# Cross-attention and RWKV layer: gate's factor product ahead of the receptance projection, its multiply and add on GpSimd

## What was changed

Gate's factor product moves to between spreads 1 and 2. ScalarE copies its result from PSUM to a new tile, `gate_mix`; GpSimd multiplies that by sx and adds xa, ahead of its loop over t. The multiply on VectorE and the add inside GpSimd's loop are gone. The four tiles of the receptance projection now follow spreads 2, 3, 4 and 5, one each; before, two stood between spreads 1 and 2. Spreads 6 and later keep their order. The sum over heads of r times k (into the bank that held gate's factor product) now waits for ScalarE's copy.

```diff
--- before.py
+++ after.py
@@ -200,6 +200,7 @@
         v32, k32, r32 = place(KT, T), place(KT, T), place(KT, T)
         rk = place(KT, T)
         gate, gate_w, gate_b = place(KT, T), place(KT, T), place(KT, T)
+        gate_mix = place(KT, T)
         z_at = -(-top[0] // 8) * 8
         Z = place(RS, KT, T)
         v2 = pair("v_values", KT, T)
@@ -297,7 +298,7 @@
         dec1_full, dec_tanh, dec2_full, dec_exp, w_done = sems(
             "dec1_full", "decay_tanh", "dec2_full", "decay_exp", "decay_done")
 
-        proj_full = sem("projections_full")
+        proj_full, gate_mixed, gate_lerp = sems("projections_full", "gate_product_kept", "gate_lerp_done")
         v_kept, v_hi, v_lo, k_kept, r_kept, pick_done = sems(
             "v_kept", "v_rounded", "v_rest", "k_kept", "r_kept", "pick_ready")
         vb_full, a_done, scan_done, p_pool, p_dve, y_full, ku_done, rk_done, rk_full, bonus_done = sems(
@@ -641,15 +642,11 @@
 
             spread(0)
             spread(1)
-            project(REC, "Wr", (0, 1))
+            mix_product(GATE)
             spread(2)
-            project(REC, "Wr", (2,))
-            spread(3)
-            project(REC, "Wr", (3,))
-            spread(4)
-            mix_product(GATE)
-            spread(5)
-            spread(6)
+            for m in range(KT):
+                project(REC, "Wr", (m,))
+                spread(3 + m)
             spread(7)
             spread(8)
             collect(0)
@@ -663,7 +660,7 @@
             collect(3)
             pe.wait_ge(rk_done, 1)
 
-            pe.wait_ge(lerp_done, GATE + 1)
+            pe.wait_ge(gate_mixed, 1)
             pe.matmul(PS[:, RK_BANK, 0:N], const("rk_sum"), flat(rk), start=True, stop=True).then_inc(rk_full, 1)
             spread(15)
             collect(4)
@@ -905,6 +902,8 @@
             for m in range(KT):
                 act.activation(rk[:, m, :], PS[:, PROJ_BANK[KEY], m * T:(m + 1) * T], ACT.Copy,
                                scale=col("bonus", m)).then_inc(ku_done, 1)
+            act.wait_ge(mixf_full, GATE + 1)
+            act.copy(gate_mix, bank(MIXF_BANKS[GATE])).then_inc(gate_mixed, 1)
             act.wait_ge(proj_full, 3 * KT)
             act.copy(r32, bank(PROJ_BANK[REC])).then_inc(r_kept, 1)
 
@@ -1141,8 +1140,6 @@
                 if t + 1 < RS:
                     outer(t + 1)
                 scan(t)
-                if t == 4:
-                    interpolate(GATE)
                 if t == 8:
 
                     dve.wait_ge(ku_done, KT)
@@ -1250,10 +1247,13 @@
                 pool.tensor_tensor(fr_w[1][:, k, :], l1_w["fWr"][:, k, :], fr_w[0][:, k, :].bitcast(F32),
                                    ALU.subtract).then_inc(fw_lo, 1)
 
+            pool.wait_ge(gate_mixed, 1)
+            pool.tensor_tensor(lerp[GATE], gate_mix, sx, ALU.mult).then_inc(gate_lerp, 1)
+            pool.wait_ge(gate_lerp, 1)
+            pool.tensor_tensor(xf[GATE], lerp[GATE], xe[:, :, 1:T + 1], ALU.add).then_inc(xf_pool, 1)
+
             pool.wait_ge(r_kept, 1)
             for t in BY_POOL:
-                if t == 5:
-                    mix(GATE)
                 pool.wait_ge(scan_done, t + 1)
                 pool.tensor_tensor(Z[:, t, :, :], Z[:, t, :, :], r32, ALU.mult).then_inc(p_pool, 1)
             for k in range(KT):
```

## The computation

```python
def _forward(x, state, ...):                      # second layer (L1), T=100 tokens, C=512, 32 heads of 16
    xa = _ln(x, ln1_w, ln1_b)
    sx = concat([state[:, 1][:, None], xa[:, :-1]], axis=1) - xa
    t = tanh((xa + sx * maa_x) @ maa_w1).reshape(B, L, 5, -1)
    mw, mk, mv, mr, mg = einsum('blfd,fdc->blfc', t, maa_w2)   # five factor products
    xr = xa + sx * (maa_r + mr)
    xg = xa + sx * (maa_g + mg)                   # likewise xw, xk, xv
    w = exp(-exp(time_decay + tanh(xw @ decay_w1) @ decay_w2))
    r, k, v = xr @ Wr.T, xk @ Wk.T, xv @ Wv.T
    g = silu(xg @ Wg.T)
    def step(s, (k_l, v_l, w_l, r_l)):
        a = k_l[..., :, None] * v_l[..., None, :]
        out = einsum('bhs,bhst->bht', r_l, faaaa * a + s)
        return a + w_l[..., None] * s, out
    y = group_norm(scan(step, s0, (k, v, w, r)))
    x = x + y * g @ Wo.T
    xc = _ln(x, ln2_w, ln2_b)                     # then the channel mix
    rr = sigmoid(xr2 @ fWr.T); kk = square(relu(xk2 @ fWk.T))
    return x + rr * (kk @ fWv.T)
```

## Where the time went without the edit

| | |
|---|---|
| median of 3 runs | 166.88 us |
| lowest, highest | 166.59, 184.12 us |
| profiled execution | 166.06 us |
| its span on the slowest core | 164.3 us (cores 159.4 to 164.3) |
| TensorE (PE) busy | 150.7 us, 92% |
| VectorE (DVE) busy | 101.5 us, 62% |
| ScalarE (ACT) busy | 79.1 us, 48% |
| GpSimd (POOL) busy | 31.7 us, 19% |
| granted TensorE clock, slowest core | 0.979 |

### Its profile

The page is one execution under the profiler, slowest core; times in us unless marked ns, Lnnn a source line. Parts: engine busy times, 40 slices in busy tenths (PEclk is TensorE's granted clock), DMA queues, the critical chain, the costliest instruction groups (busy, mean ns, idle before and its releaser), DMA issues.

```text
span 164.3 us, 2774 instructions; the slowest of 8 cores (159.4 to 164.3 us)
## 1 busy us (share of the span) xinstructions
PE 150.7 (92%) x1055; PEld 124.3 (76%) x1055; DVE 101.5 (62%) x244; ACT 79.1 (48%) x197; POOL 31.7 (19%) x55
## 2 busy tenths in 40 slices
PE   7199975999999998999999979999989999999992
PEld 7099863777878676888988669999947744888981
DVE  0033469963578852767666656645899997436813
ACT  3024229360178565798877677417210390207710
POOL 1000000000005500000000100391199778300000
PEclk9959999599999999999999999999999999999999
DMA  5999999998999610699999991000000000000001
GB/s 84 220 241 211 200 345 258 308 341 293 286 309 347 263 54 0 190 309 308 311 327 305 327 409 62 0 4 2 0 0 4 0 0 0 2 4 0 0 0 50
DMA packets 5281, 26.18 MB, mean 159 GB/s; under 512 B 700, under 2 KB 1768, under 8 KB 3604
## 3 DMA queue, kind: packets, MB, share of 16 engines
q1 hardware_dynamic: 5268, 26.01, 51.9%
HBM read 25.80 MB, written 0.20 MB: 158 GB/s over the span
## 4 chain that ended last, share of the span: by engine, by line
PE 68%; DMA 8%; SPq 6%; DVE 6%; ACT 5%; POOL 4%; issue 2%; DVEq 0%; ACTq 0%
PE PS L578 9%; PE PS L521 9%; DMA arena<-in_v_w 8%; PE PS L362 8%; PE PS L364 7%; PE PS L363 7%; PE PS L432 4%; POOL arena L1258 3%; PE PS L629 3%; PE PS L718 2%; PE PS L638 2%; PE PS L615 2%; PE PS L561 2%; PE PS L469 2%; PE PS L454 2%; SPq L322 2%
## 5 line engine op out<-in xcount | busy, mean ns | idle before, releaser
L778 ACT ACTIVATE arena<-arena 100x461 f32<-100x461 f32 x16 | 10.8, 675 | 15.0 <-DVE arena L986 14.8
L521 PEld LDWEIGHTS PS<-arena 128*128 128x128 f32 x128 | 16.3, 191 | 1.7 <-issue 0.4
L1258 POOL TENSOR_TENSOR arena<-arena 128x400 f32<-128x400 f32 x15 | 15.3, 1036 | 10.1 <-ACT arena L909 7.3
L521 PE MATMUL PS<-arena 128*128 128x100 f32 x128 | 16.2, 273 | 0.2 <-DVE arena L1042 0.2
L578 PE MATMUL PS<-arena 128*128 128x100 f32 x128 | 15.9, 275 | 0.3 <-POOL arena L1245 0.3
L578 PEld LDWEIGHTS PS<-arena 128*128 128x128 f32 x128 | 15.5, 192 | 0.7 <-issue 0.6
L1137 DVE TENSOR_TENSOR_SCAN arena<-PS,arena 128x400 f32<-128x400 f32 x16 | 15.6, 979 | 0.0
L369 PE MATMUL PS<-arena 128*128 128x128 f32 x96 | 14.5, 303 | 1.0 <-POOL h_lo L1210 1.0
L369 PEld LDWEIGHTS PS<-arena 128*128 128x128 f32 x96 | 13.6, 215 | 2.0 <-POOL h_lo L1210 1.0
L1218 POOL TENSOR_TENSOR arena<-arena 100x512 f32<-100x512 f32 x2 | 2.5, 1286 | 50.0 <-DMA arena<-in_mlp_b 50.0
L1055 DVE TENSOR_TENSOR down_w_lo<-arena,down_w_hi 128x512 fp32r<-128x512 f32 x16 | 11.0, 687 | 0.4 <-ACT down_w_hi L834 0.3
(11 more groups left out here) (186 smaller groups left out, 342.5 us busy)
## 6 DMA issues: line engine op xcount, KB each, us to landing
arena<-in_up_w SPq DMA_DIRECT2D x1, 4096.0 KB, 25.2
arena<-in_down_w SPq DMA_DIRECT2D x1, 4096.0 KB, 32.0
arena<-in_mix_w SPq DMA_DIRECT2D x1, 1280.0 KB, 8.7
arena<-in_q_w SPq DMA_DIRECT2D x4, 256.0 KB, 7.5
arena<-in_k_w SPq DMA_DIRECT2D x4, 256.0 KB, 8.4
arena<-in_v_w SPq DMA_DIRECT2D x1, 1024.0 KB, 12.5
arena<-in_out_w SPq DMA_DIRECT2D x1, 1024.0 KB, 20.7
arena<-in_Wv SPq DMA_DIRECT2D x1, 1024.0 KB, 11.8
```

The costliest lines, as they stand in the source:

```text
L521: mm = pe.matmul(PS[:, UP_BANKS + j % 4, 0:T], up_w[:, k, j * P:(j + 1) * P], normed[:, k, :], start=(k == 0), stop=(k == KT - 1))
L778: act.activation(probs[g % 2][0:T, j, :], S[0:T, hd % 4, :], ACT.Exp, scale=-1.0, bias=neg_max[0:T, hd:hd + 1], accum_out=row_sum[0:T, hd: ...
L1258: pool.tensor_tensor(Z[:, t, :, :], Z[:, t, :, :], r32, ALU.mult).then_inc(p_pool, 1)
```

## Expected

The prediction took VectorE's sixteen rounds of outer product and scan as the bound where the change acts. A closed wait of 0.43 us and a removed multiply of 0.47 us sum to 0.9 us: 166.88 - 0.9 gives 166.0 us, range 165.1 to 166.9.

## On the chip

Run time went down by 0.85%.

| | before | after |
|---|---|---|
| median of 18 runs, run side by side | 166.71 us | 165.08 us |
| ratio, 95% interval | | 0.9915, 0.9888 to 0.9942 |
| profiled execution, span of its slowest core | 166.06, 164.3 us | 165.61, 163.8 us |
| TensorE, VectorE, GpSimd busy | 150.7, 101.5, 31.7 us | 150.0, 99.9, 32.5 us |
| from the first outer product to the first add of y | 25.54 us | 24.53 us |

A forecast was written before the change was run, and what follows sets the result against it.

The forecast's parts named there:

- VectorE sets the pace, and 0.43 us of waiting plus 0.47 us of multiply leave it: VectorE's sixteen rounds: the wait before the third outer product closes and gate's multiply leaves, 0.9 us together.
- That TensorE's last stretch begins with a spread released by VectorE, and so moves with it: TensorE without a gap from about 129.76 us to the collects' end at 139.08: moves forward by the same 0.9 us.
- After the change the same engine still leads: Later spreads alternating with one tile: 1.26 us per pair against VectorE's round of 1.36 us, so no new wait there.
- GpSimd starts late and catches up by product 12 or 13: GpSimd's products: begin near 120.1 us instead of 118.65, about 0.5 us behind net, level before the last collects.
- The early collects may stall TensorE: Strongest other side: GpSimd doesn't catch up, collects stall TensorE and delay spreads, 167.5 us; no separate chance given.

## Afterwards

### Why the prediction was right in sign and size, and what it left out

The main cause: the stretch from the first outer product to the first add of y fell from 25.54 to 24.53 us, because VectorE lost 0.51 us of waiting for spread 2 and 0.47 us of gate's multiply, and because gate's add was taken from GpSimd's loop at the same time, so that TensorE could follow. The whole change had a ratio of 0.9915 and, in a second set of runs, 0.9934. The kernel before with only the order of the receptance tiles changed had 1.003 (0.9996 to 1.0065): VectorE's wait was gone, but GpSimd's add, and with it gate's projection, came 0.50 us later. The changed kernel with two receptance tiles ahead of spread 2 as well as gate's product had 1.0046 (1.0013 to 1.0079): the multiply stayed off VectorE, but its wait for spread 2 grew to 1.39 us. Each of the two runs keeps one half of the change and makes something else worse, so they show that no half is enough by itself in that form; what moving the multiply and add would give in the old order of the tiles was not run.

A spread is the pair of matmuls with which TensorE fills one of three banks for one of VectorE's sixteen outer products, so each spread from number 3 on needs the bank of an earlier outer product. TensorE is without a gap from spread 13 on, and spread 13 starts when the later of two is there: VectorE, which must have read the bank, or TensorE, which works through the tiles of gate's projection between the spreads. The seven traces line up like this, and the stretch is the same within 0.06 us on all eight cores of each; here and below, +x us counts from the first outer product:

| kernel | spread 13 starts | who came last | spread 13 to the first add of y | stretch |
|---|---|---|---|---|
| before | 14.83 | VectorE | 10.71 | 25.54 |
| changed | 14.16 | TensorE | 10.37 | 24.53 |
| changed, one multiply more on VectorE | 14.29 | VectorE | 10.71 | 25.00 |
| changed, two multiplies more on VectorE | 14.77 | VectorE | 10.71 | 25.48 |
| changed, two tiles ahead of spread 2 | 15.24 | VectorE | 10.71 | 25.95 |
| before, order alone | 15.29 | TensorE | 10.38 | 25.67 |
| changed, first collects later | 14.25 | TensorE | 10.36 | 24.61 |

Point by point:

- "VectorE sets the pace, and 0.43 us of waiting plus 0.47 us of multiply leave it": right, and shown. One multiply put back on VectorE lengthened the stretch by 0.46 us, a second by 0.48 us. The wait was mis-sized: 0.43 us is the idle time between the end of one record and the start of the next, and in a full row the records overlap (a scan of 0.98 us is followed after 0.90). By starts the wait was 0.51 us. So the sum is 0.98 us, not 0.9, beside 1.01 measured in the stretch.
- "That TensorE's last stretch begins with a spread released by VectorE, and so moves with it": half right, and this is the step that was incomplete. TensorE's work without a gap began one spread earlier than the prediction read it, with spread 13 and not with spread 14, and VectorE did release that spread, at +14.83 us. But TensorE has a path of its own to the same point, which the prediction didn't add up. Gate's projection, four tiles that alternate with spreads 11 to 14, had waited for GpSimd's add until +11.17 us. Its work of 3.62 us up to spread 13 would have brought TensorE there at +14.79, and with the 10.38 us that follow where TensorE doesn't wait, the stretch would be 25.17 us. That is an estimate from these rows; it says that in the kernel before a saving on VectorE alone could give at most 0.37 us. The new order of the tiles makes that path longer still, because GpSimd starts later: with the new order and the add left in GpSimd's loop, VectorE's last product was ready 0.53 us sooner, but then VectorE stood 1.71 us for TensorE, whose gate projection had itself stood 1.30 us for the add and started at +11.67. In the changed kernel GpSimd starts at +6.86 us. With the add still behind five products, which took 6.08 us from the first product to gate's projection in that run, the projection would start at about +12.9 us and the stretch would be about 26.9 us, again an estimate. So taking the add out of the loop was the condition for the gain, and the prediction counted it only as relief for GpSimd. That TensorE's own path became short enough, 24.53 us, was luck as far as the prediction goes.
- "After the change the same engine still leads": only just. TensorE now comes to spread 13 at +14.16 us. VectorE's eleventh outer product starts at +13.19, and in the run with one multiply more the spread followed that product's start by 0.62 us, so VectorE's release would be at about +13.81. A spread that waits costs 0.24 us more than one met busy, and the next 0.10 more, 0.34 together (10.71 against 10.37). 13.81 + 10.71 = 24.52 and 14.16 + 10.37 = 24.53: the two paths are level, which is why one multiply more costs its full 0.46 us and why the prediction's sum by VectorE holds.
- "GpSimd starts late and catches up by product 12 or 13": right. It began at +6.86 us against +5.07 (1.8 us later, forecast 1.5), and its fourteenth product, number 13 when they are counted from 0, was the first that waited for VectorE.
- "The early collects may stall TensorE": this, the forecast's other side, did happen, 0.67 us ahead of collect 0, but it delayed no spread that VectorE needed. Moving the first two collects one spread later removed it and gave nothing (stretch 24.61 us): TensorE then waited 0.52 us for VectorE ahead of spread 9 instead.
- The total: 166.0 us was forecast, 0.9 us less than 166.88. Measured were 165.08 us against 166.71 side by side; by the ratio of 0.9915 the gain is 1.4 us (1.0 to 1.9), and 1.1 us (0.4 to 1.8) in the second set of runs. The raw median lies right at the lower end of the range of 165.1 to 166.9; 0.9915 of 166.88 is 165.5, well inside it. The stretch accounts for 1.0 us. Whether some tenths more come from elsewhere isn't settled: from the first add of y to the end both traces take 22.9 us, and ahead of the first outer product the change touches nothing.

One worry was whether GpSimd, busier beside VectorE now, would slow it. The Trainium skill, page "SBUF — State Buffer", section "🔬 SBUF: two separate sides", says that VectorE and GpSimd exclude each other on a shared pair of ports in certain cases, one of them being a VectorE operation with two SBUF inputs beside a GpSimd operation that reads SBUF. VectorE's outer product and scan each read one operand from PSUM. The trace agrees: beside GpSimd's thirteen products in a row the scan takes 0.98 us as it does without them, and a product is done every 1.00 us.

### What to carry to other kernels

When several engines feed one point of an in-order queue, add up the path of each to that point before crediting a saving on one of them: here the change took 0.98 us from VectorE's path, but TensorE's path over GpSimd's add would have ended only 0.37 us (an estimate) ahead of it. Ask too what a reordering does to the other paths: the one that spared VectorE 0.51 us made the other path 0.50 us longer, and by itself gave nothing. An operation moved off a busy engine also leaves the queue of the engine that waited behind it, and that may be the half of the change that lets the other half count. Read waits in a full row from start to start; the idle column leaves out what overlapping records hide.

### What was not expected of the hardware

A spread (two matmuls of 400 columns) counts 0.39 us in TensorE's chain of work when TensorE comes to it busy and 0.63 or 0.64 us when it has waited for VectorE to free its bank, at a granted clock of 1.00, 2.4 GHz, in the stretch from 128.5 to 139 us of the traces before and after and of the three other kernels in which it waited (one and two multiplies put on VectorE, two tiles put ahead of spread 2). The Trainium skill, page "TensorE: Matmul & The Clock Gate", section "Step-by-step: what each phase is for", explains that back-to-back matmuls hide their draining under the next one's filling and that a single one can't; the traces show the loss only as a sum, 0.24 us, and don't split it.

In the four kernels in which spread 13 waited, the next spread, number 14, counts 0.48 to 0.50 us. The two losses together are 0.34 us (10.71 against 10.36 to 10.38 us for the same work). The second looks like another, very short wait for VectorE rather than an echo of the first. In the kernel before, VectorE's twelfth outer product and the first matmul of spread 14 stand at

```profile
129.16 0.55 DVE L1131 TENSOR_TENSOR arena<-PS,arena 128x396 f32<-128x396 f32 x1
```

```profile
129.76 0.45 PE L615 MATMUL PS<-v_values_lo,pick 128*128 128x400 f32 x1
```

The matmul starts 0.60 us after the outer product that frees its bank, and in the other three kernels 0.59 to 0.60 us; spread 13 starts 0.61 to 0.62 us after the outer product that frees its own. The tile of gate's projection ahead of spread 14 had begun 0.88 to 0.90 us earlier, against 0.81 us where VectorE was well ahead, in the kernel before with only the order of the tiles changed. No run separates the two causes.
